# Moving an edge scatter from the first graph layer into the attention stage

### What is the reference?

```python
x = x + gnn0(layernorm(x), adj)          # D^-1/2 (A+I) D^-1/2 X W^T + b, A is 8192 x 8192
x = x + moe0(layernorm(x))               # router, top 2 of 8 experts
x = x + gnn1(layernorm(x), adj)          # attention: softmax over (adj > 0), then elu
x = x + moe1(layernorm(x), edge_index)   # graph attention over 524288 edges gives the gates

# inside moe1
e = leaky_relu(a_src[src] + a_dst[dst])
ee = exp(e - segment_max(e, dst)[dst])
alpha = ee / segment_sum(ee, dst)[dst]
agg = segment_sum(h[src] * alpha, dst)
```

### What was edited?

VectorE's slots and words lie next to each other in `edge`. GpSimd now stores both with one DMA to a DRAM tensor `rank_d` and goes on. In the attention, ahead of the addition of blocks 0, 1 and 2, it loads a third of the ranks into the space of `gates`, waits, issues 128 indirect DMAs and waits for them. The signal that the edges are sorted comes after the third part. VectorE no longer waits for it ahead of the attention. Small staging copies go away; `last_in` now shares the semaphore of `edges_in`.

```diff
+    rank_d = nc.dram_tensor("edge_ranks", (BLOCKS, P, 2 * W), I32, kind="Internal").ap()
...
+        stg = gates[:, :, :].rearrange("p t e -> p (t e)").bitcast(I32).rearrange("p (b s n) -> p b s n", b=2, s=2)
...
-        stg_i = sb("stg_i", [P, 2, SC], I32)
-        stg_p = sb("stg_p", [P, 2, SC], I32)
...
+        pos_pay = edge[:, o:o + 2 * W].bitcast(I32)
...
-            per = W // (2 * SC)
             pool.wait_ge(pos_ready, 1)
             nb = pool.value_load(bcount[0:1, 0:1], min_val=1, max_val=BLOCKS)
             with pool.Fori(0, nb) as i:
                 pool.wait_ge(pos_ready, i + 1)
                 pool.sem_inc(sorting, 1)
-                with pool.Fori(0, per) as n:
-                    for r in range(2):
-                        pool.wait_ge(scat[r], (i * per + n) * (16 * SC) + FILL)
-                        pool.tensor_copy(stg_i[:, r, :], pos[:, bass.ds(n * (2 * SC) + r * SC, SC)]).then_inc(staged, 1)
-                        pool.tensor_copy(stg_p[:, r, :], pay[:, bass.ds(n * (2 * SC) + r * SC, SC)]).then_inc(staged, 1)
-                        pool.wait_ge(staged, (i * per + n) * 4 + (2 * r + 2))
-                        pool.sem_inc(sorting, 1)
-                        for k in range(SC):
-                            pool.indirect_dma_start(sorted_d, bass.IndirectOffsetOnAxis(ap=stg_i[:, r, k:k + 1], axis=0),
-                                                    stg_p[:, r, k:k + 1], None, bounds_check=slot_bound,
-                                                    oob_is_err=False).then_inc(scat[r], 16)
-                for r in range(2):
-                    pool.wait_ge(scat[r], (i + 1) * (per * 16 * SC) + FILL)
+                pool.dma_start(rank_d[bass.ds(i, 1)].rearrange("o p w -> p (o w)"), pos_pay).then_inc(rank_out, 16)
+                pool.wait_ge(rank_out, i * 16 + 16)
                 pool.sem_inc(blk_scattered, 1)
-            pool.sem_inc(scattered, 1)
+
+            PART = W // 3
+
+            def scatter_part(m):
+                with pool.Fori(0, nb) as i:
+                    parts = rank_d[bass.ds(i, 1)].rearrange("o p (s n) -> p (o s) n", s=2)
+                    pool.dma_start(stg[:, m % 2], parts[:, :, m * PART:(m + 1) * PART]).then_inc(scat[m], 16)
+                    pool.wait_ge(scat[m], i * (16 * PART + 16) + (16 + SCAT0[m]))
+                    pool.sem_inc(sorting, 1)
+                    for n in range(PART):
+                        pool.indirect_dma_start(sorted_d, bass.IndirectOffsetOnAxis(ap=stg[:, m % 2, 0, n:n + 1], axis=0),
+                                                stg[:, m % 2, 1, n:n + 1], None, bounds_check=slot_bound,
+                                                oob_is_err=False).then_inc(scat[m], 16)
+                    pool.wait_ge(scat[m], i * (16 * PART + 16) + (16 * PART + 16 + SCAT0[m]))
+                    pool.sem_inc(sorting, 1)
...
             for k in range(NB - 1):
+                scatter_part(k)
+                if k == 2:
+                    pool.sem_inc(scattered, 1)
                 quot, qneg = quots[k], qnegs[k]
                 pool.wait_ge(eneg, k + 1)
...
             dve.sem_inc(e_ready, 2)
-            dve.wait_ge(scattered, 1)
...
-            dve.wait_ge(last_in, 16)
+            dve.wait_ge(last_in, 16 + LAST0)
```

More of the change, by code:

```diff
@@ L318, in build @@
         blk_c = sem("blk_c"); counted = sem("counted"); rank_c = sem("rank_c"); cnt_c = sem("cnt_c"); blk_scattered = sem("blk_scattered")
-        last_in = sem("last_in"); unpacked = sem("unpacked")
+        unpacked = sem("unpacked")
         x_in = sem("x_in"); small_in = sem("small_in")
@@ L324, in build @@
         counts = sem("counts"); offs = sem("offs"); cur_moved = sem("cur_moved"); pos_ready = sem("pos_ready")
-        scat = [sem("scat0"), sem("scat1")]; staged = sem("staged"); sorting = sem("sorting")
+        scat = [sem("scat0"), sem("scat1"), sem("scat2")]; rank_out = sem("rank_out"); sorting = sem("sorting")
         gbi_ready = sem("gbi_ready"); gb_out = sem("gb_out"); gb_in = sem("gb_in"); scattered = sem("scattered")
@@ L348, in build @@
         self_in = sem("self_in"); self_exp = sem("self_exp")
+        last_in, LAST0 = edges_in, 16
         pt_in, PT0 = f_in, 16 * FT // FU
@@ L544, in _ @@
             FILL = 16 * 4
+            SCAT0 = [FILL, FILL, 0]
             slot_bound = pool.to_reg(NG * GE - 1)
```

### What did one profiled run look like?

One profiled execution on the slowest core, in us unless ns is written; L12 is line 12 of the kernel. 1 busy time (PEld: TensorE's weight loads), 2 busy tenths in 40 slices (PEclk: granted clock), 3 DMA queues, 4 the chain that ended last, 5 costly groups with the idle time before them and its releaser, 6 DMA issues.

```text
span 3817.2 us, 67927 instructions
## 1 busy us (share of the span) xinstructions
PE 3166.1 (83%) x24453; PEld 3021.2 (79%) x24454; DVE 2135.6 (56%) x3639; ACT 864.8 (23%) x1668; POOL 1117.5 (29%) x1082
## 2 busy tenths in 40 slices
PE   0349998959999998888649979989899868886898
PEld 0348998959999998878649979979799858776675
DVE  7958967731211002221349989999999633334432
ACT  4987111200000006555300000000000211111343
POOL 2000000077777762643200020020200047775000
PEclk8655999979999999999769989989899755555999
DMA  9899898998778896666338858857677321110001
GB/s 365 347 422 407 338 387 311 380 346 288 235 254 312 268 323 197 212 183 195 98 118 295 294 223 285 302 209 284 241 272 275 110 24 8 8 8 6 0 0 44
DMA packets 241916, 846.94 MB, mean 222 GB/s; under 512 B 57629, under 2 KB 123809, under 8 KB 154274
## 3 DMA queue, kind: packets, MB, share of 16 engines
q1 hardware_dynamic: 204866, 804.34, 59.0%
q0 software_dynamic: 31392, 22.61, 2.8%
q10 hardware_dynamic: 5568, 18.89, 1.3%
HBM read 806.83 MB, written 39.41 MB: 222 GB/s over the span
## 4 chain that ended last, share of the span: by engine, by line
PE 53%; issue 14%; DVE 11%; POOL 8%; DMA 7%; ACT 4%; SPq 3%; DVEq 1%; POOLq 0%; ACTq 0%; PEldq 0%
PE ps L1708 16%; PE ps L1507 15%; POOL work L676 7%; PE ps L1451 4%; PE ps L1654 3%; PE ps L1669 3%; PE ps L1566 3%; PE ps L1554 2%; DMA work<-in_adj 2%; PE ps L1435 2%; DVE work L1201 2%; DMA work<-in_adjT 2%; DMA work<-expert_weights 2%; ACT work L1780 2%; DVE edge L810 1%
## 5 line engine op out<-in xcount | busy, mean ns | idle before, releaser
L1708 PE MATMUL ps<-feat,work 128*128 x8192 | 937.2, 278 | 88.9 <-DVE work L1201 88.9
L1708 PEld LDWEIGHTS ps<-feat,work 128*128 128x128 f32 x8192 | 934.2, 195 | 92.8 <-issue 92.8
L1507 PE MATMUL ps<-feat,work 128*128 (+1 forms) x5120 | 582.7, 277 | 40.2 <-DMA work<-in_adjT 40.2
L1507 PEld LDWEIGHTS ps<-feat,work 128*128 128x128 f32 x5120 | 581.6, 194 | 41.5 <-issue 41.1
L1201 DVE SCALAR_TENSOR_TENSOR work<-work 128x2048 f32<-128x2048 f32 x256 | 593.7, 2335 | 15.8 <-DMA work<-in_adjT 12.8
L615 POOL DMA_INDIRECT sorted_edges<-stg_p,stg_i x384 | 402.4, 1048 | 140.1 <-issue 120.1
L676 POOL DMA_INDIRECT work<-node_table,work x320 | 319.4, 998 | 415.6 <-DVE work L1315 318.4
L1780 ACT ACTIVATE work<-work 128x2048 f32<-128x2048 f32 x160 | 306.9, 1924 | 338.0 <-DMA work<-in_adj 338.0
L1204 DVE TENSOR_SCALAR work<-work,fac 128x2048 f32<-128x2048 f32 x256 | 372.6, 1497 | 17.5 <-DMA work<-score_factors 16.7
L1451 PE MATMUL ps<-feat,work 128*128 x3072 | 347.7, 277 | 3.6 <-DMA work<-in_adjT 3.6
L1451 PEld LDWEIGHTS ps<-feat,work 128*128 128x128 f32 x3072 | 346.8, 193 | 4.6 <-issue 4.5
(11 more groups left out here) (362 smaller groups left out, 3399.7 us busy)
## 6 DMA issues: line engine op xcount, KB each, us to landing
work<-in_adjT SPq DMA_DIRECT2D x512, 1024.0 KB
work<-in_adj SPq DMA_DIRECT2D x160, 1024.0 KB, 10.1
work<-expert_weights SPq DMA_DIRECT2D x160, 322.0 KB, 3.5
expert_rows<-zeros_b SPq DMA_DIRECT2D x4, 2560.0 KB, 25.2
work<-expert_rows SPq DMA_DIRECT2D x40, 256.0 KB
expert_out<-work SPq DMA_DIRECT2D x40, 256.0 KB
work<-score_factors ACTq DMA_DIRECT2D x4, 2048.0 KB, 11.6
sorted_edges<-stg_p,stg_i POOLq DMA_INDIRECT x384
```

What stands on the lines that cost most here:

```text
L1507: return pe.matmul(ps[:, kb + t // 4, (t % 4) * P:(t % 4 + 1) * P], at, featx[:, j, :], start=False, stop=False, skip_group_check=True)
L1708: ins = pe.matmul(ps[:, t // 3, (t % 3) * 129:(t % 3 + 1) * 129], at6[r][:, t * P:(t + 1) * P], feath[:, j, 0:129], start=False, stop=Fals ...
```

### How fast was the old version?

| what | value |
|---|---|
| median of 3 runs | 3817.7 us (3814.02 to 3832.05) |
| profiled execution, its span | 3819.06 us, 3817.2 us |
| TensorE busy | 3166.1 us, 83% of the span |
| VectorE busy | 2135.6 us, 56% |
| GpSimd busy | 1117.5 us, 29% |
| L615, scatter issues on GpSimd, x384 | 402.4 us busy, 1048 ns each |
| L1708, attention product on TensorE, x8192 | 937.2 us busy, 88.9 us idle before it, released by L1201 |
| attention stage | about 1976 to 3010 us |

### What was expected?

It took VectorE (3.63 us a tile) and TensorE (3.66 us) both to bound the attention. From 3817.7 us it subtracted 3 for less traffic and added 30 for losses in the attention: about 3845 us, range 3808 to 3910.

### Did it help?

Run time went up by 4.9%.

The changed kernel takes 4009.41 us (median of 4 runs, 4004.73 to 4011.66) against 3822.95 us in runs of the kernel before. The ratio is 1.0486, 95% interval 1.0456 to 1.0516: slower by 186 us, outside the range that was forecast.

A forecast was written before the change was run, and what follows sets the result against it.

The forecast's parts named there:

- The first stretch off the path: Ahead of the experts: GpSimd's 500 us of scatter are off the path; removing them credits 0 to 5 us for less traffic.
- The price of an issue: Scatter in the attention: 2.02 us an issue beside a VectorE tensor operation, about 128 x 2.35 = 300 us a part.
- Parts 0 and 1 fit and part 2 just about does: Attention: part 0 starts early and additions are wanted only half way through the next block of some 263 us.
- VectorE loses 0.1 us to each issue: Attention: each of 384 issues costs VectorE 0.1 us, an estimate without a row, 38 us in all.
- The direction: Whole kernel: slower, chance 0.56, against 0.34 for within 0.5% and 0.10 for faster.
- Tiles held up by small writes: Attention: small scattered writes delay a tile now and then; no size of its own given.
- The way to faster that was named: Attention and experts: VectorE loses nothing to issues, earlier expert rows spare weight waits; about 3795 us, chance of faster 0.10.

### Why was the prediction wrong in size and right in direction?

**What made the kernel slower.** In the attention an indirect DMA issue of GpSimd takes 3.68 us with its gap, not 1.27, while VectorE's mask operation reads two operands from SBUF. A part of 128 issues then does not fit beside a block, GpSimd adds the finished block to the residual too late, and VectorE stands still for it twice, 95.7 and 108.4 us, 204.1 us together. With the mask operation's second operand taken from PSUM, and nothing else altered in the changed kernel, an issue fell to 1.67 us, both waits went, and the kernel took 3813.2 us in place of 4009.4 (3823 before the change).

The Trainium skill, page "SBUF — State Buffer", section "Who interferes with whom", states that a VectorE instruction with two SBUF inputs contends with a GpSimd instruction that reads SBUF, and that one with a single SBUF input outside the two-port modes does not. The runs agree: an issue took 3.68 us with two SBUF inputs of the mask operation and 1.67 us with one, and what was left above 1.27 us fell beside the multiply.

**The first stretch off the path: right.** The prediction said that freeing GpSimd ahead of the experts is worth 0 to 5 us. VectorE's addition that starts the experts came at 1426.5 us, 1431.9 before. In the three profiles with the scatter moved away it came at 1426.5 to 1427.8 us, in the three with it there at 1430.2 to 1431.9, so 2 to 5 us earlier. At the attention's first multiply nothing of that is left that shows: 1976.8 to 1987.1 us without the scatter, 1976.1 to 1994.3 us with it. With the scatter put back to its old place, all else as in the changed kernel, the time was 3821.1 us, no different from before (0.9977 to 1.0009), so the detour of the ranks through DRAM costs nothing that shows.

**The price of an issue: the step that failed.** The prediction took 2.35 us with the gap, from an issue of 2.02 us beside a tensor operation of VectorE (2.02 and 0.30 are 2.32), and so about 300 us for a part; the measured 3.68 us would make 128 x 3.68 = 471 us, against a block of some 263 us. The row came from a stretch where VectorE's operations had gaps of idle time between them. There an issue ended 0.84 us after the operation that it met, though the next one began 0.03 us behind (the issue of 784.25 us). In the attention mask operations follow each other at once, and an issue waited out two in a row and the first multiply behind them: 6.61 us.

**"Parts 0 and 1 fit and part 2 just about does": wrong, by that price.** From 2325 to 2608 us only 74 issues of part 1 went out. The other 54 ran at 1.27 us after VectorE had stopped. Part 0, which began 60 us ahead of the attention, delayed its addition too, from about 2217 to 2298 us, but not beyond the middle of the next block.

**VectorE loses 0.1 us to each issue, 38 us in all (30 in the sum): wrong.** Beside the issues its mask operation and multiply kept 2288 and 1341 ns. Together they fell from 966.3 to 930.5 us (372.6 + 593.7 before, 343.4 + 587.1 after). What does slow VectorE is an addition of GpSimd: beside the first one, in the kernel before, two multiplies took 7.65 us in place of 2.60 and two mask operations 8.79 in place of 4.49.

```profile
2216.58 7.65 DVE L1204 TENSOR_SCALAR work<-work,fac 128x2048 f32<-128x2048 f32 x2
2224.15 8.79 DVE L1201 SCALAR_TENSOR_TENSOR work<-work 128x2048 f32<-128x2048 f32 x2
2232.86 10.97 DVE L1204 TENSOR_SCALAR work<-work,fac 128x2048 f32<-128x2048 f32 x2
```

These six took 27.4 us in place of some 9.7. In the changed kernel two of the three additions ran while VectorE stood still, and twice that difference, 35.4 us, is about the 35.8 us that the two groups fell by. All of the loss comes by the late additions.

**The direction: right by luck.** The forecast was slower because of this loss of VectorE and of delayed tiles. The first did not occur and the second was small; the slowdown came from the late additions, which the prediction had put at nothing, since the parts were to fit.

**Tiles held up by small writes: hardly.** VectorE's waits for tiles grew from 12.8 to 25.3 us. With the PSUM operand the same scatter ran beside the same stream, the waits for tiles were 18.6 us, and both waits for the additions were gone, so the traffic is not the cause of those.

**The sum, after the fact.** 204.1 us of waits, 12.5 us more for tiles, 35.8 us less in VectorE's operations: 180.8 us. From the first multiply of the attention to the last layer's first load of sorted edges it was 1280.1 us (1983.6 to 3263.7), before 1101.4 us (1976.1 to 3077.5): 178.7 us more. The attention also began 7.5 us later in the profiled run; with the same code ahead of it, the run with the PSUM operand began at 1976.8 us, and the kernel before with that operand at 1994.3 us, so I put that down to no part of the change.

**The way to faster that was named** (VectorE loses nothing to the issues, and the expert stage waits less for weights, 3795 us): the first condition held; TensorE's waits for the experts' weights only went from 22.5 to 20.3 us. The result did not come, because GpSimd's lateness was what mattered.

### What carries over to other kernels?

Before moving GpSimd work to where it is idle, look at what VectorE does there: an indirect DMA issue beside back-to-back operations with two SBUF operands cost three times its price, and GpSimd's idle time there was not room to use. Price it from a stretch with the same VectorE operations, as densely packed, and ask which waits stand behind GpSimd in program order. If the work must stand there, take the second operand from PSUM where that is possible, or put the additions that others wait for ahead of the work that nobody waits for. Neither is shown as a whole: the PSUM banks of the run here held no weights, so its 3813.2 us lacks the cost of bringing them there, and the second was not tried.

### What was not expected of the hardware?

- An issue waited through several VectorE instructions: up to 6.61 us, where the longest of them is 2.29 us. In the changed kernel an issue of 6.61 us ends 0.1 us after the change from one multiply to the next (2035.28 + 1.34 = 2036.62 us; the issue ends at 2030.12 + 6.61 = 2036.73 us), not after the mask operation that it met first. The Trainium skill, page "SBUF — State Buffer", section "Summary: rules for kernel authors", says that the second one to issue blocks until the first has finished; here the issue also waited through instructions behind the first, and the measurement decides.
- In the attention of the changed kernel the ends of the 189 long issues fall in two groups, 0.84 us after the end of an operation of VectorE (81 issues), or 0.12 us after the end of a multiply (108). It looks as if an issue of 0.97 us needed what VectorE holds twice, once near its start and once near its end, the mask operation being in the way of the first alone. That is inferred from these ends; no run tests it.
- The mask operation takes as long with an operand from PSUM as with both from SBUF, 2279 against 2288 ns, and in the kernel before the exchange alone is worth 0.3 to 0.7%: TensorE's idle time ahead of the attention product fell from 88.9 to 71.0 us. Much of that can be read from the trace: beside GpSimd's first addition two mask operations now took 4.47 us and not 8.79, and all of them together 579.6 us and not 593.7.
